# Shorter score and retrieval products in a decaying retrieval, and a last projection written to other PSUM banks

## The diff under test

In the retrieval, the first 71 keys meet only the first 71 queries: `score` and `retrieve` use 71 columns for the first part instead of 141, so `decay` and `weight` hold 212 values per head instead of 282, and the operations that build `decay` are cut in two. `retrieve` takes the second part first. `fill` runs two identity products instead of four. In the mixing, `project(7)` writes to four banks that the mixing has used before (`last_ps`) and no longer waits for VectorE's reading of `project(6)`; it waits for the mixing's last read of its value bank instead. Eight identity products are put ahead of the mixing's last turn.

```diff
+REACH = (HALF, SEQ)
+SERVED = (slice(0, HALF), slice(HALF, HALF + SEQ))
...
-        product = lambda r: y_ps[r][:, 0:OCTET * rows_of(r)].rearrange("p (b a) -> p b a", a=rows_of(r))
+        last_ps = [t[:] for t in mixing.qk_ps] + [t[:].rearrange("p a b -> p (a b)") for t in mixing.v_ps + [mixing.turn_ps]]
+        product = lambda i, r: (last_ps[r] if i == len(steps) - 1 else y_ps[r])[:, 0:OCTET * rows_of(r)].rearrange("p (b a) -> p b a", a=rows_of(r))
...
-                    if i:
+                    if 0 < i < len(steps) - 1:
                         pe.wait_ge(h_made, i)
...
+                pe.wait_ge(mixing.qk_sb, LAST)
+                for n in range(8):
+                    pe.matmul(mixing.qk_ps[0][:, 0:P], W["ident"][:], W["ident"][:], start=True, stop=True)
                 mixing.turn(pe, GROUPS[-1])
                 pe.wait_ge(mixing.turned_made, GROUPS[-1] + 1)
                 project(6)
+                pe.wait_ge(mixing.prod2_made, LAST)
                 project(7)
...
                 for h in range(HEADS):
-                    a = act.activation(decay[:, h], W["a2_distance"][:], ACT.Exp, scale=log_decay[0:HALF, h:h + 1])
+                    for f in range(2):
+                        a = act.activation(decay[:, h, SERVED[f]], distance[:, f, 0:REACH[f]], ACT.Exp, scale=log_decay[0:HALF, h:h + 1])
...
-                ve.tensor_tensor(decay[:], decay[:], W["a2_later"][:].unsqueeze(1).broadcast_to([HALF, HEADS, 2, SEQ]), ALU.mult)
+                for f in range(2):
+                    ve.tensor_tensor(decay[:, :, SERVED[f]], decay[:, :, SERVED[f]],
+                                     later[:, f, 0:REACH[f]].unsqueeze(1).broadcast_to([HALF, HEADS, REACH[f]]), ALU.mult)
...
-        weight = [sb(f"weight{s}", [HALF, HEADS, 2, SEQ]) for s in range(2)]
+        weight = [sb(f"weight{s}", [HALF, HEADS, HALF + SEQ]) for s in range(2)]
...
-                                mm = pe.matmul(s_ps[0:HALF, h, f * SEQ:(f + 1) * SEQ], qk_all[rows, 1, k0:k0 + HALF],
-                                               qk_all[rows, 0, b * SEQ:(b + 1) * SEQ], start=True, stop=True)
+                                mm = pe.matmul(s_ps[0:HALF, h, SERVED[f]], qk_all[rows, 1, k0:k0 + HALF],
+                                               qk_all[rows, 0, b * SEQ:b * SEQ + REACH[f]], start=True, stop=True)
...
-                    for f in range(2):
+                    for f in (1, 0):
...
-                            mm = pe.matmul(o_ps[j % 2][rows, c * SEQ:(c + 1) * SEQ], v_all[:, v0:v0 + HD], weight[b % 2][:, h, f],
-                                           start=(f == 0), stop=(f == 1))
+                            mm = pe.matmul(o_ps[j % 2][rows, c * SEQ:c * SEQ + REACH[f]], v_all[:, v0:v0 + HD], weight[b % 2][:, h, SERVED[f]],
+                                           start=(f == 1), stop=(f == 0))
...
-                    for n in range(4):
+                    for n in range(2):
                         pe.matmul(idle_ps[:, n * P:(n + 1) * P], core.w["ident"][:], core.w["ident"][:], start=True, stop=True)
...
-                        ve.tensor_tensor(weight[b % 2][:, heads].rearrange("p h f q -> p h (f q)"), s_ps[0:HALF, heads, 0:2 * SEQ],
-                                         decay[:, heads].rearrange("p h f q -> p h (f q)"), ALU.mult).then_inc(weight_made, 1)
+                        ve.tensor_tensor(weight[b % 2][:, heads], s_ps[0:HALF, heads, 0:HALF + SEQ], decay[:, heads], ALU.mult).then_inc(weight_made, 1)
```

More of the change, by code:

```diff
@@ L1246, in project @@
                             rows = slice(ROWS * r, ROWS * (r + 1))
-                            mm = pe.matmul(product(r), w_par[par][rows, e], tok[rows, q * OCTET:(q + 1) * OCTET, 0:rows_of(r), e],
+                            mm = pe.matmul(product(i, r), w_par[par][rows, e], tok[rows, q * OCTET:(q + 1) * OCTET, 0:rows_of(r), e],
                                            start=(e == 0), stop=(e == HEADS - 1))
@@ L1315, in add @@
                                     out = res[:, bs, at:at + a1 - a0]
-                                    op = ve.scalar_tensor_tensor(out, product(r)[:, :, HEADS * w + a0:HEADS * w + a1],
+                                    op = ve.scalar_tensor_tensor(out, product(i, r)[:, :, HEADS * w + a0:HEADS * w + a1],
                                                                  W["wp_b"][:, 0:1], out, ALU.add, ALU.add)
@@ L1558, in unit_heads @@
         w_made, w_sb, ones_made, decay_made = (sem(n) for n in ("w_made", "w_sb", "ones_made", "decay_made"))
+        distance, later = W["a2_distance"], W["a2_later"]
         is_unit = lambda u: 0 <= u < UNITS
@@ L1700, in decay_retrieval @@
         log_decay = sb("log_decay", [P, HEADS])
-        decay = sb("decay", [HALF, HEADS, 2, SEQ])
+        decay = sb("decay", [HALF, HEADS, HALF + SEQ])
         unit_heads(nc, core, qk_all, v_all, v_w, o_w, log_decay, decay)
-        weight = [sb(f"weight{s}", [HALF, HEADS, 2, SEQ]) for s in range(2)]
+        weight = [sb(f"weight{s}", [HALF, HEADS, HALF + SEQ]) for s in range(2)]
         got = [sb(f"got{s}", [P, N]) for s in range(2)]
```

## The program it belongs to

```python
def _L1_attn_ref(x, w_qkv, w_proj, b_proj):        # x rolled by 32, windows of 64
    qkv = (xw @ w_qkv.T).reshape(B * nw, W, 3, H, C // H)
    q, k, v = (qkv[:, :, 0], qkv[:, :, 1], qkv[:, :, 2])
    attn = softmax(jnp.einsum('bwhd,bwgd->bwhg', q, k) * SCALE, axis=-1)
    out = jnp.einsum('bwhg,bwgd->bwhd', attn, v)
    out = out.transpose(0, 2, 1, 3).reshape(B * nw, W, C)
    out = out @ w_proj.T + b_proj
...
def _L2_attn_ref(x, ...):                          # T = 141, H = 4 heads of 32
    scores = jnp.einsum('bhqd,bhkd->bhqk', q, k)
    diff = pos[None, :] - pos[:, None]             # key minus query
    mask = (diff > 0).astype(scores.dtype)
    expo = jnp.clip(diff.astype(jnp.float32) - 1.0, 0.0, None)
    scores = scores * (decay[:, None, None] ** expo[None] * mask[None])
    retrieved = jnp.einsum('bhqk,bhkd->bhqd', scores, v)
    return retrieved.transpose(0, 2, 1, 3).reshape(B, T, C) @ o_w.T * out_scale
```

## Where the time went without the edit

| | before |
|---|---|
| median of 3 runs | 2134.21 us |
| profiled execution, its own time | 2128.97 us |
| span of the profile | 2127.2 us |
| mean granted TensorE clock | 0.935 of full speed |
| TensorE matmuls busy | 1589.8 us (75%) |
| VectorE busy | 1606.9 us (76%) |
| ScalarE busy | 1357.4 us (64%) |
| GpSimd busy | 614.5 us (29%) |
| retrieval's main loop, by the timeline | 1220.74 to 1310.08 us |
| `project(6)` to the next layer, by the timeline | 575.23 to 588.45 us |

### One profiled run, no edit

One profiled execution on the slowest core, in us unless ns is written; L12 is line 12 of the kernel. 1 busy time (PEld: TensorE's weight loads), 2 busy tenths in 40 slices (PEclk: granted clock), 3 DMA queues, 4 the chain that ended last, 5 costly groups with the idle time before them and its releaser, 6 DMA issues. The chain is left out here.

```text
span 2127.2 us, 42241 instructions
## 1 busy us (share of the span) xinstructions
PE 1589.8 (75%) x14908; PEld 1113.4 (52%) x14908; DVE 1606.9 (76%) x4101; ACT 1357.4 (64%) x3338; POOL 614.5 (29%) x914
## 2 busy tenths in 40 slices
PE   3699996996655555655557798766666689999995
PEld 1488883443522222322224475655555478888873
DVE  5666668998789888998865655799999745565656
ACT  1258773453059999999993202399999556666643
POOL 2135544443220000000002201166666323333322
PEclk8799998998679999999998899899999889999997
DMA  5000002000000000000000000000000000000001
GB/s 156 6 8 15 15 23 86 28 30 1 1 6 1 1 1 1 1 1 1 1 1 1 1 2 1 5 10 10 10 10 11 1 1 1 2 1 1 1 1 44
DMA packets 29009, 26.65 MB, mean 13 GB/s; under 512 B 11170, under 2 KB 23120, under 8 KB 28672
## 3 DMA queue, kind: packets, MB, share of 16 engines
q1 hardware_dynamic: 27360, 22.26, 3.5%
q0 software_dynamic: 864, 1.43, 0.3%
q10 hardware_dynamic: 576, 0.26, 0.0%
HBM read 16.96 MB, written 2.34 MB: 9 GB/s over the span
## 5 line engine op out<-in xcount | busy, mean ns | idle before, releaser
L1448 PE MATMUL f_sum_ps<-f_value,f_cols 128*32 128x282 f32 x4096 | 272.0, 407 | 225.9 <-ACT f_value L1464 225.9
L1448 PEld LDWEIGHTS f_sum_ps<-f_value,f_cols 128*32 128x32 f32 x4096 | 121.7, 110 | 376.2 <-ACT f_value L1464 279.3
L1464 ACT ACTIVATE f_value<-f_sin_at 128x4512 f32<-128x4512 int16 x64 | 252.8, 3950 | 3.0 <-DVE f_sin_at L1490 3.0
L1464 ACT ACTIVATE f_value<-f_cos_at 128x4512 f32<-128x4512 int16 x64 | 252.8, 3950 | 0.0
L1482 DVE TENSOR_SCALAR f_angle<-normed,f_scale,f_shift 128x2256 int16<-128x2256 f32 x128 | 180.1, 1450 | 0.6 <-PEq L314 0.6
L800 PE MATMUL f_s_ps<-f_k_all,f_qbd 128*128 128x141 f32 x576 | 97.1, 307 | 91.0 <-ACT f_prob L877 87.3
L1984 ACT ACTIVATE a_prob<-a_s_ps,a_negmax 128x141 f32<-128x141 f32 x288 | 105.5, 376 | 76.0 <-DVE a_negmax L2019 75.1
L1862 POOL TENSOR_TENSOR a_prob<-a_prob,a_rinv 128x384 f32<-128x384 f32 x96 | 79.5, 828 | 248.0 <-DVE a_rinv L2031 248.0
L1372 POOL TENSOR_TENSOR h<-h,normed 128x1128 f32<-128x1128 f32 x2 | 5.1, 2574 | 503.4 <-ACT normed L1468 503.4
L800 PEld LDWEIGHTS f_s_ps<-f_k_all,f_qbd 128*128 128x128 f32 x576 | 77.9, 197 | 113.4 <-ACT f_prob L877 70.3
L1490 DVE TENSOR_SCALAR f_sin_at<-f_angle 128x4512 int16<-128x4512 int16 x64 | 85.4, 1335 | 42.9 <-ACT f_value L1464 42.6
(11 more groups left out here) (370 smaller groups left out, 4448.5 us busy)
## 6 DMA issues: line engine op xcount, KB each, us to landing
m_w<-in_m_w SPq DMA_DIRECT2D x16, 256.0 KB, 2.9
m_share<-expert_share SPq DMA_DIRECT2D x8, 512.0 KB, 8.9
f_qbd<-f_q_all SPq DMA_DIRECT2D x256, 8.8 KB, 1.8
a_qbd<-a_q_all SPq DMA_DIRECT2D x128, 17.6 KB, 1.9
out_h<-h SPq DMA_DIRECT2D x4, 564.0 KB, 2.8
tok_x<-in_x SPq DMA_DIRECT2D x4, 512.0 KB, 13.1
h<-in_txt POOLq DMA_DIRECT2D x1, 1232.0 KB, 12.3
w_f_we<-in_f_we SPq DMA_DIRECT2D x1, 1024.0 KB
```

Of the source, the lines that this page charges most:

```text
L1448: mm = pe.matmul(sum_ps[j % 2][q][32 * p:32 * (p + 1), 0:N], cols[:, j, r, cs], value[a % 3][:, i, t0:t0 + N], start=(r == 0 and cs == 1), ...
L1464: act.activation(value[a % 3][:], at[k % 2][:], ACT.Sin, bias=-math.pi, scale=STEP).then_inc(value_made, 1)
```

## A guess before measuring

The prediction took TensorE's ordered list to bound the retrieval. It summed 21.6 us there (1.35 a pair, 16 pairs) and 2.2 in the mixing to 23.8 us off, so 2110.4 us, range 2104 to 2121.

## Measured

The kernel now needs 0.99% less time.

The changed kernel takes 2112.05 us (median of 4 runs, 2109.11 to 2114.08) against 2133.46 us for the kernel before (median of 4, 2132.56 to 2134.47): a ratio of 0.9901, 95% interval 0.9888 to 0.9913, or 21.4 us less. The forecast was 2110.4 us. One later execution of the kernel before took 2916.05 us at a mean granted clock of 0.742 and is left out of the comparisons.

A forecast was written before the change was run, and what follows sets the result against it.

The forecast's parts named there:

- TensorE's list sets the pace: Retrieval loop: TensorE's ordered list, not VectorE's work, bounds a step; a step without output product takes 2.36 us, a pair 5.40.
- The identity products, sized at 0.55 us a step: Retrieval loop: dropping half the identity products takes half of their 1.09 us, 0.55 us a step.
- The narrower products, sized at 0.2 us a step: Retrieval loop: a quarter fewer score and retrieval columns, at most 0.32 of 1.27 us, counted as 0.2 us a step.
- VectorE comes close behind: Retrieval loop: VectorE's loop with the scores puts the next scores' second half 0.05 to 0.1 us later than TensorE would.
- The mixing, 2.2 us: End of the mixing: the last projection's 2.00 us wait for VectorE goes, the last turn gains some tenths; together 2.2 us.
- The sum: Whole kernel: 21.6 us from 16 retrieval pairs plus 2.2 from the mixing, 23.8 us off, giving 2110.4 us.
- The way to the other side, a falling clock: Retrieval loop: granted clock falls from 1.00 to 0.5, a pair grows to some 7.4 us, about 2164 us; slower 0.05.

## Review

### Why the prediction came out right, and which terms were off

The main cause of the 21.4 us: in the retrieval's loop TensorE's ordered list sets the pace, and the change took 1.20 of 5.40 us off a pair of sequences, 19.2 us in 16 pairs, at a granted clock that stayed at 1.00. 0.90 us of that are two identity products a sequence that no longer stand in the list (1.09 to 0.64 us a step); narrower score and retrieval products give 0.45, and 0.15 us comes back as new waiting for VectorE. The whole loop became 19.8 us shorter. The mixing gave the remaining 2.8 us of what the two traces show, 22.6 us in the changed stretches.

- **TensorE's list sets the pace (right).** The forecast took the pace from TensorE's list and not from VectorE's work on the scores. With two identity products in place of four and nothing else, VectorE's work as before, the kernel took 2123.4 us against 2133.4; that could not have helped if VectorE's loop had set the pace. With the narrower products alone, VectorE's operations shortened to 1.10 us with them, a pair fell by 0.46 us, about what TensorE's own pieces lost (0.11 of the scores and 0.11 of the retrieval, twice), and the kernel took 2125.9 us.
- **The identity products, sized at 0.55 us a step (too large).** This is the step that failed. The forecast halved the whole 1.09 us from the first identity product to the retrieval. In the trace only the 0.11 us that each of the eight records adds goes with their number, 0.90 us; the other 0.19 is there with four records as with eight. So only 0.90 halves: 0.45 a step, 3.2 us less in 32 steps than forecast. In the trace of the kernel before about half of the fixed 0.19 stands behind the first record (the second starts 0.21 us after it) and half ahead of the retrieval (0.20 us after the last record starts), where the other records follow one another at 0.11 us. The Trainium skill, TensorEngine Tiling (Array Packing), section Key Properties, says that a change of the array's tiling mode drains TensorE. The trace agrees in that both parts stand beside a change of form, 32-row scores to 128-row identity products and these to 32-column retrieval products; that the drain is their cause no run here shows.
- **The narrower products, sized at 0.2 us a step (right).** Measured 0.22: scores 0.66 to 0.55, retrieval 0.61 to 0.50. A quarter of the columns would be 0.32 of 1.27 us; a third of that did not come.
- **VectorE comes close behind (right in size, misplaced).** The forecast took 0.15 us a pair back, spread over both steps; the trace has 0.15, all in the step with the output product. With two identity products but VectorE's old 564 values a row that wait was 0.32 us; with 424 values and TensorE's full columns (a kernel that leaves out part of the scores) all but 0.02 of it was gone and a pair fell from 4.83 to 4.55 us. So VectorE's shortening is worth something only once TensorE's list is short.
- **The mixing, 2.2 us (mechanism right, size 0.6 too small).** The forecast was the last projection's 2.00 us of waiting plus some tenths from a faster turn. With the last projection in other banks alone, the stretch from the projection before it to the next layer fell from 13.22 to 10.99 us. The eight identity products ahead of the last turn add about 0.5 us, argued from the difference between that run and the whole change: the turn takes 0.55 us in place of 0.88 or 0.90, and the last two projections with their adding 10.87 in place of 10.99.
- **The sum.** Forecast 21.6 + 2.2 = 23.8; in the two traces 19.8 + 2.8 = 22.6; by the medians 21.4. That it came so close is in part luck: the identity products were 3.2 us short of the forecast, while the narrower products, the ends of the loop and the mixing each gave some 0.6 to 0.8 more. The difference between the traces and the medians is within the 5.0 us by which runs of the changed kernel differ.
- **The way to the other side, a falling clock (did not come, but was near).** With one identity product a sequence (one run) the granted clock was 0.50 through nearly all of the loop, a pair took 6.30 us and the kernel 2145.4 us, slower than before the change. With none it was 0.50 too, a pair took 5.28 and the kernel 2126.7 us. The forecast gave this way a chance of 0.05. The row that it shows for the clock, TensorE busy 86.97 of 89.00 us at 1.00, was no ground for that: the busy share does not tell the two cases apart (67.55 of 69.53 us at 1.00 with two, 60.00 of 60.00 at 0.50 with one). That two were enough came out right without having been shown. Its price, 7.4 us a pair, was not measured, since two held the clock.

### What to carry to other kernels

Products that are there only to hold the clock cost time where TensorE's ordered list sets the pace, and dropping half of them was the larger part of this gain; but how many are needed is found only by trying, since here two a sequence held 1.00 and one fell to 0.50 and lost more than all the rest had won. When halving a block, take from the trace what one record more adds (0.11 us here) and what is left of the whole (0.19 of 1.09 us) and does not halve. When one engine runs close behind another, shorten both in one change: VectorE's shorter operations gave nothing while four identity products stood in TensorE's list, and 0.28 us a pair with two.

### What the runs showed of the hardware

- TensorE's records can fill a stretch and the granted clock still stay at 0.50: 60.00 of 60.00 us with one identity product a sequence, 15.00 of 15.00 with none; with two it was 1.00 at 67.55 of 69.53 us. The Trainium skill, TensorE: Matmul & The Clock Gate, section "What's actually happening", says that "activity releases the throttle". Taken as records that fill a stretch, that does not hold here, and the measurement decides. Such records can hold waiting, though: without identity products the second scores of a pair stood 1.37 us ahead of the retrieval, the first 0.94.
- Without identity products the clock was 1.00 in 1219 to 1220, at the loop's start, fell to 0.50 by 1221 and did not come back before the end of the loop. With one a sequence it was 1.00 in 1221 to 1223 and 0.50 from 1224 on.
- At the lower clock the loop's pieces did not all double: scores 0.62 to 1.01 us, retrieval 0.57 to 0.94, the output product 0.74 to 1.31, VectorE's operations 1.10 as before. With its narrower products and without the 2.18 us of identity products a pair, the kernel at 0.50 (5.28 us a pair) was still faster than the one before at 1.00 (5.40).
